# Front of a fused kernel: bias seed as three bf16 products, experts' bias into the accumulator tile, LSTM four iterations later

### What does this kernel compute?

```python
# 1 spiking layer, a scan over T
ut = a * (ut - st) + (1.0 - a) * (wx_t + st @ Vz)
st = spike_boxcar(ut - THRESHOLD)
# 2 experts on the spikes
for e in range(E):
    h = relu(xs @ W1[e] + b1[e])
    ye = h @ W2[e] + b2[e]
    y = y + (e_sorted == e)[:, None] * ye
out = scatter_add(y * p_sorted[:, None])
x = x + out
# 3 LSTM on x, a scan over T
a = x_t @ Wx + b + prev_h @ Wh
i, f, o = sigmoid(a[:, :H]), sigmoid(a[:, H:2*H]), sigmoid(a[:, 2*H:3*H])
g = tanh(a[:, 3*H:])
next_c = f * prev_c + i * g
next_h = o * tanh(next_c)
# 4
x = x + transformer(hs)
```

### What does the change do?

- The LSTM's bias `bx` (4x128, float32) is split by GpSimd at the start into three bf16 parts, and its seed is three bf16 products in three successive iterations, in place of one float32 product.
- The experts' bias product `b2 x gateT` is made in iterations 8 and 11, with the accumulator's layout, into the PSUM tile of the experts' results, and VectorE adds it to `acc`. In iteration 29 `acc` is only transposed.
- Each LSTM step runs four iterations later (`LAG`), the last four steps in a block 10. Blocks 0 to 2 and 8 to 10 are written out, and 3 to 7 are the loop.
- The input products are made one an iteration, and the seeds stand in other iterations: bank 1 in 6 to 8 (bias) and 9 to 12 (input), bank 0 in 22 to 24 (bias), 30, 31 and 0, 1 of the next block (input). Before: 5, 8, 11 and 20, 30, 31.

```diff
+LAG = 4
+        pick_bf = sb("pick_bf", [4, SG * 4 * B], BF16)
+        bxp = sb("bxp", [4, 3, 128], BF16)
+        bxr = sb("bxr", [4, 128])
...
-        def lstm_of(b):
-            return not whole(b) or b >= 2
+        def step_of(b, j):
+            return (b - 2) * BS + j - LAG
+
+        def lstm_of(b, j):
+            return not whole(b) or 0 <= step_of(b, j) < T
 
         def blocks(eng, body):
-            body(0)
-            body(1)
-            with eng.Fori(2, NB) as b:
+            for b in range(3):
                 body(b)
-            body(NB)
-            body(NB + 1)
+            with eng.Fori(3, NB) as b:
+                body(b)
+            for b in range(NB, NB + 3):
+                body(b)
 
         UP0 = 4
+        B2_AT = (8, 11)
...
                         if e:
                             pe.wait_ge(acc_ok, (c * E + e - 1) * CTILES + i + 1)
+                            if e == i + 1:
+                                pe.wait_ge(b2_ok, c * CTILES + i + 1)
...
+                if j in B2_AT:
+                    i = B2_AT.index(j)
+                    pe.wait_ge(gateT_ok, c + 1)
+                    pe.wait_ge(acc_ok, (c * E + i) * CTILES + i + 1)
+                    pe.matmul(p_tile[i][:, 0:128], gateT[:, i, :], b2[:], start=True, stop=True).then_inc(b2_mm, 1)
                 if j == 29:
                     pe.wait_ge(acc_ok, (c * E + E) * CTILES)
                     for i in range(CTILES):
-                        pe.matmul(p_y[:, i * 128:(i + 1) * 128], acc[:, i, :], ident[:], start=True, stop=False)
-                        last = pe.matmul(p_y[:, i * 128:(i + 1) * 128], b2[:], gateT[:, i, :], start=False, stop=True)
+                        last = pe.transpose(p_y[:, i * 128:(i + 1) * 128], acc[:, i, :], ident[:])
                     last.then_inc(out_mm, 1)
 
-            def seed_bias(k):
-                pe.matmul(p_gates[k][:], bx[:], pick_gate[:], start=True, stop=False, skip_group_check=True)
+            def seed_bias(k, part):
+                pe.matmul(p_gates[k][:], bxp[:, part, :], pick_bf[:], start=(part == 0), stop=False, skip_group_check=True)
...
             def lstm_seeds(b, j):
-                if lstm_of(b):
-                    if j == 5:
-                        seed_bias(1)
-                    if j in (8, 11):
-                        for g in (0, 1) if j == 8 else (2, 3):
-                            seed_input(b - 2, 1, g)
+
+
+                first, second = LAG + 2, LAG + SG + 2
+                if not whole(b) or 2 <= b <= NB + 1:
+                    if first <= j < first + 3:
+                        seed_bias(1, j - first)
+                    if first + 3 <= j < first + 7:
+                        seed_input(b - 2, 1, j - first - 3)
+                    if j < 2:
+                        seed_input(b - 2, 0, 2 + j)
                 if moe_of(b):
-                    if j == 20:
-                        if whole(b) and b == 1:
+                    if second <= j < second + 3:
+                        if whole(b) and b == 1 and j == second:
                             pe.wait_ge(in_lstm, 16 * 5)
                             pe.wait_ge(start_ok, 1)
-                        seed_bias(0)
-                    if j in (30, 31):
+                        seed_bias(0, j - second)
+                    if j >= BS - 2:
                         pe.wait_ge(x1_ok, b)
-                        for g in (0, 1) if j == 30 else (2, 3):
-                            seed_input(b - 1, 0, g)
+                        seed_input(b - 1, 0, j - BS + 2)
...
+                            if e == i + 1:
+                                dve.wait_ge(b2_ok, c * CTILES + i + 1)
                             dve.scalar_tensor_tensor(acc[:, i, :], y, g, acc[:, i, :], ALU.mult, ALU.add).then_inc(acc_ok, 1)
+                if j in B2_AT:
+                    i = B2_AT.index(j)
+                    dve.wait_ge(b2_mm, c * CTILES + i + 1)
+                    dve.wait_ge(acc_ok, (c * E + i) * CTILES + i + 1)
+                    dve.tensor_tensor(acc[:, i, :], acc[:, i, :], p_tile[i][:, 0:128], ALU.add).then_inc(b2_ok, 1)
...
                     split(whp, wh[:], whr[:])
+                    link(pool.tensor_copy(pick_bf[:], pick_gate[:]))
+                    split(bxp, bx[:], bxr[:])
                     pool.nop().then_inc(start_ok, 1)
```

More of the change, by code:

```diff
@@ L127, in front @@
             sem("h_mm"), sem("h_ok"), sem("y_mm"), sem("acc_ok"), sem("out_mm"), sem("x1_ok"))
+        b2_mm, b2_ok = sem("b2_mm"), sem("b2_ok")
         gates_mm, th_ok, pr_ok, cell_ok, tc_ok = (
@@ L263, in lstm_seeds @@
             def lstm_seeds(b, j):
-                if lstm_of(b):
-                    if j == 5:
-                        seed_bias(1)
-                    if j in (8, 11):
-                        for g in (0, 1) if j == 8 else (2, 3):
-                            seed_input(b - 2, 1, g)
+                first, second = LAG + 2, LAG + SG + 2
[6 more added lines that the diff above has]
+                        seed_input(b - 2, 0, 2 + j)
                 if moe_of(b):
-                    if j == 20:
-                        if whole(b) and b == 1:
+                    if second <= j < second + 3:
+                        if whole(b) and b == 1 and j == second:
                             pe.wait_ge(in_lstm, 16 * 5)
                             pe.wait_ge(start_ok, 1)
-                        seed_bias(0)
-                    if j in (30, 31):
+                        seed_bias(0, j - second)
+                    if j >= BS - 2:
                         pe.wait_ge(x1_ok, b)
-                        for g in (0, 1) if j == 30 else (2, 3):
-                            seed_input(b - 1, 0, g)
+                        seed_input(b - 1, 0, j - BS + 2)
             def lstm_mm(b, j):
-                t = (b - 2) * BS + j
+                t = step_of(b, j)
+                s = (j - LAG) % BS
                 for ready, k, parts in ((h1_ok, 0, (0, 1, 2)), (h2_ok, 1, (0, 1)), (h3_ok, 2, (0,))):
@@ L286, in lstm_mm @@
                         for g in range(4):
-                            col = (j % SG * 4 + g) * B
-                            last = pe.matmul(p_gates[j // SG][:, col:col + B], whp[:, w, g * 128:(g + 1) * 128], hp[:, k, :],
+                            col = (s % SG * 4 + g) * B
+                            last = pe.matmul(p_gates[s // SG][:, col:col + B], whp[:, w, g * 128:(g + 1) * 128], hp[:, k, :],
                                              start=False, stop=(k == 2), skip_group_check=True)
@@ L300, in body @@
                 for j in range(BS):
-                    if lstm_of(b):
+                    if lstm_of(b, j):
                         lstm_mm(b, j)
@@ L328, in lstm_gates @@
             def lstm_gates(b, j):
-                t = (b - 2) * BS + j
+                t = step_of(b, j)
+                s = (j - LAG) % BS
                 act.wait_ge(gates_mm, t + 1)
-                act.activation(th[:, 0:4 * B], p_gates[j // SG][:, j % SG * 4 * B:(j % SG + 1) * 4 * B], ACT.Tanh).then_inc(th_ok, 1)
+                act.activation(th[:, 0:4 * B], p_gates[s // SG][:, s % SG * 4 * B:(s % SG + 1) * 4 * B], ACT.Tanh).then_inc(th_ok, 1)
                 act.wait_ge(cell_ok, t + 1)
@@ L428, in hidden @@
             def hidden(b, j):
-                t = (b - 2) * BS + j
-                o, to = th[:, 2 * B:3 * B], h[:, j % 2, :]
+                t = step_of(b, j)
+                o, to = th[:, 2 * B:3 * B], h[:, (j - LAG) % 2, :]
                 dve.wait_ge(tc_ok, t + 1)
@@ L535, in copies @@
             def copies(b, j):
-                t = (b - 2) * BS + j
+                t = step_of(b, j)
                 pool.wait_ge(hfull, t + 1)
-                pool.tensor_tensor(hs[:].rearrange("p (b t) -> p b t", t=T)[:, :, bass.ds(t, 1)], h[:, j % 2, :].unsqueeze(2),
+                pool.tensor_tensor(hs[:].rearrange("p (b t) -> p b t", t=T)[:, :, bass.ds(t, 1)], h[:, (j - LAG) % 2, :].unsqueeze(2),
                                    halves[:, 0:B].unsqueeze(2), ALU.mult).then_inc(hs_ok, 1)
@@ L547, in body @@
                     split(whp, wh[:], whr[:])
+                    link(pool.tensor_copy(pick_bf[:], pick_gate[:]))
+                    split(bxp, bx[:], bxr[:])
                     pool.nop().then_inc(start_ok, 1)
-                if lstm_of(b):
-                    for j in range(BS):
+                for j in range(BS):
+                    if lstm_of(b, j):
                         copies(b, j)
```

### What did one profiled run look like?

The page is one execution under the profiler, slowest core; times in us unless marked ns, Lnnn a source line. Parts: engine busy times, 40 slices in busy tenths (PEclk is TensorE's granted clock), DMA queues, the critical chain, the costliest instruction groups (busy, mean ns, idle before and its releaser), DMA issues.

```text
span 2503.7 us, 100933 instructions
## 1 busy us (share of the span) xinstructions
PE 2210.1 (88%) x38761; PEld 1662.1 (66%) x38761; DVE 1925.7 (77%) x6272; ACT 1474.2 (59%) x3309; POOL 1285.1 (51%) x1346
## 2 busy tenths in 40 slices
PE   5888889886499999999999999999999999999995
PEld 3766677665266766766666666766766666666663
DVE  4666667655488888888888888888888888888882
ACT  1222222222267777777777777777777777777774
POOL 3000000000366666666666666666666666666661
PEclk9655555555699999999999999999999999999997
DMA  2000000000300001100011000100011000110000
GB/s 69 2 3 3 3 3 2 3 2 2 100 28 28 26 23 58 34 26 22 26 59 32 24 26 26 61 28 26 22 29 65 22 26 26 32 32 26 26 22 21
DMA packets 44965, 68.48 MB, mean 27 GB/s; under 512 B 14804, under 2 KB 22668, under 8 KB 43664
## 3 DMA queue, kind: packets, MB, share of 16 engines
q1 hardware_dynamic: 43648, 65.42, 8.5%
q10 hardware_dynamic: 1168, 1.06, 0.1%
HBM read 21.37 MB, written 1.05 MB: 9 GB/s over the span
## 4 chain that ended last, share of the span: by engine, by line
PE 32%; DVE 17%; ACT 12%; issue 11%; DVEq 1%; POOL 1%; ACTq 1%; SPq 0%; DMA 0%; POOLq 0%
PE p_qk L787 6%; PE p_b L895 4%; PE p_so L859 4%; PE p_so L881 4%; PE p_a L911 3%; PE p_v L798 3%; DVE t_smax L1162 3%; PE p_a L822 2%; ACT t_qT L1001 2%; DVE t_sinp L1138 2%; PE p_v L911 2%; DVE t_ssub L1166 2%; ACT L1071 2%; DVE t_nv L1191 2%; PE p_so L873 1%
## 5 line engine op out<-in xcount | busy, mean ns | idle before, releaser
L1257 POOL TENSOR_TENSOR t_cosp<-t_cosp,t_sinp 128x512 f32<-128x512 f32 x384 | 497.2, 1303 | 126.3 <-DVE t_sinp L1138 126.2
L1263 POOL TENSOR_TENSOR t_qkn<-t_cosp,t_rn 128x512 f32<-128x512 f32 x384 | 392.1, 1042 | 284.8 <-DVE t_rn L1156 284.8
L787 PE MATMUL p_qk<-t_wqkv,t_xs 128*128 (+1 forms) x768 | 365.8, 599 | 19.9 <-DMA t_wqkv<-in_wqkv 17.5
L538 POOL TENSOR_TENSOR hs<-h,halves 128x8 f32 (+1 forms) x256 | 53.5, 209 | 551.1 <-DVE h L434 551.1
L1135 DVE TENSOR_TENSOR t_cosp<-p_qk,t_tab 128x512 f32<-128x512 f32 x384 | 263.4, 686 | 93.6 <-ACT t_sq L979 61.1
L288 PEld LDWEIGHTS p_gates<-hp,whp 128*128 128x128 bf16 x6144 | 197.0, 105 | 161.5 <-DVE hp L432 122.4
L1286 POOL TENSOR_TENSOR t_prob<-t_prob,t_pinv 128x512 f32<-128x512 f32 x192 | 200.1, 1042 | 184.4 <-DVE t_pinv L1175 184.4
L288 PE MATMUL p_gates<-hp,whp 128*128 128x8 bf16 x6144 | 211.4, 169 | 94.2 <-DVE hp L432 82.4
L1010 ACT ACTIVATE t_prob<-t_ssub 128x512 f32<-128x512 f32 x192 | 121.0, 630 | 238.5 <-DVE t_ssub L1166 238.5
L787 PEld LDWEIGHTS p_qk<-t_wqkv,t_xs 128*128 128x128 f32 x768 | 146.9, 192 | 124.8 <-issue 110.5
L331 ACT ACTIVATE th<-p_gates 128x32 f32<-128x32 f32 x256 | 50.4, 197 | 297.4 <-PE p_gates L288 297.4
(11 more groups left out here) (176 smaller groups left out, 5202.7 us busy)
## 6 DMA issues: line engine op xcount, KB each, us to landing
t_vp<-t_vn SPq DMA_DIRECT2D x192, 192.0 KB, 2.4
t_wqkv<-in_wqkv SPq DMA_DIRECT2D x6, 1536.0 KB, 8.1
t_vp<-t_vn SPq DMA_DIRECT2D x192, 32.0 KB, 2.0
t_wo<-in_wo SPq DMA_DIRECT2D x6, 512.0 KB, 3.9
t_w<-in_w SPq DMA_DIRECT2D x6, 342.0 KB, 3.2
w<-in_e_w SPq DMA_DIRECT2D x2, 1024.0 KB
t_w<-in_w SPq DMA_DIRECT2D x6, 171.0 KB
xT<-in_xT SPq DMA_DIRECT2D x4, 256.0 KB, 5.6
```

Of the source, the lines that this page charges most:

```text
L787: pe.matmul(p_qk[j][:], xs[:, j * 128:(j + 1) * 128], wqkv[:, bass.ds(base, QK)], start=True, stop=True).then_inc(qk_mm, 1)
L1257: pool.tensor_tensor(cosp[:, j, :], cosp[:, j, :], sinp[:, j, :], ALU.add).then_inc(add_ok, 1)
L1263: pool.tensor_tensor(qkn[:, j, :].rearrange("p (h d) -> p h d", d=HD), cosp[:, j, :].rearrange("p (h d) -> p h d", d=HD), rn[:, j, :].unsq ...
```

### How long did it take before?

| | |
|---|---|
| median of 3 runs | 2502.23 us (2502.08 to 2505.84) |
| the profiled execution | 2505.53 us, span 2503.7 us, mean granted clock 0.881 |
| busy in the span | PE 2210.1 us (88%), DVE 1925.7 (77%), ACT 1474.2 (59%), POOL 1285.1 (51%) |
| 380 to 460 us, front: busy of 80 us | PE 70.52, weight loads 55.96, DVE 54.36, ACT 22.46, POOL 7.13; granted clock 0.54 |
| 1400 to 2503 us, transformer | granted clock 0.98 |
| LSTM tanh of the gates | 256 in all, the last begins at 645.4 us |

### What was expected?

Bound: the LSTM round's 1.97 us floor, or TensorE at the lower clock where matmul work is more. Six full blocks save 9 us, blocks 1, 8, 9 5, a loop turn 2, the lag loses 4: 2490 us, range 2478 to 2501.

### Did it help?

The kernel needs nearly the same time, 0.3% less.

| | before | after |
|---|---|---|
| median | 2502.15 us (2499.50 to 2506.31, 6 runs) | 2494.85 us (2492.80 to 2499.27, 6 runs) |
| ratio after to before | | 0.997, 95% interval 0.9957 to 0.9984 |
| span of the profiled execution | 2503.7 us | 2495.0 us |
| last LSTM tanh begins | 645.36 us | 637.70 us |

The account below looks back on a forecast made before the run.

Parts of the forecast that it names:

- Iteration 29 falls to about 2.0 us, 1.8 saved: Iteration 29 of a block: 3.81 us with four float32 products, about 2.0 with two transposes, 1.8 us saved.
- The bf16 seed at iterations 22 to 24 saves 0.7 us a block: Iterations 22 to 24: three bf16 bias products at 0.45 us each cost about 0.8 in all, 0.7 us saved.
- Iterations 6 to 12 cost 1.5 us more a block: Iterations 6 to 12: about 5.5 us of products, only two iterations with 0.40 slack, iteration 5's unused: 1.5 us more.
- The other side: Iterations 6 to 12 without slack, experts' accumulation wait shows: 3 us more a block, 18 us, 2508 us; slower given 0.07.
- The last iteration of a block loses 0.5 us with one input product: Last iteration of a block: one input product fewer saves about 0.5 us, as two took 1.06.
- One loop turn fewer gives perhaps 2 us: Loop over the blocks in the front: one turn fewer saves perhaps 2 us.
- The lag loses 8 us at the end and gets 4 back, net 4 lost: Four added LSTM-only iterations cost 8 us; block 2's first four, without the LSTM, save about 4: net 4 lost.
- Blocks 1, 8 and 9 give 5 us: Blocks 1, 8 and 9 of the front, with more slack, save 5 us.

### Why was the prediction right in the time, but not in all of its steps?

The prediction was 2490 us, range 2478 to 2501, faster. Measured: 2494.85 us, ratio 0.997 (0.9957 to 0.9984). The direction and the range held; the size was 7.3 us in place of 12.

**Main cause of the gain.** Two things, each measured alone. Moving the experts' bias product out of iteration 29, which also lets two float32 products with the identity become two transposes, is worth 8.6 us: with that part alone put back, the changed kernel took 2503.46 us, ratio 1.0012 (1.0002 to 1.0021). Iteration 29 fell from 3.81 to 1.96 us, where the LSTM's own round is the floor; about 1.2 us of that is paid back in iterations 6 to 12, which took 18.4 us in block 3 of the changed kernel and 17.2 with the two bias products back in iteration 29. The transposes alone were not run; an estimate from these rows is that they are the gain (0.69 us for two, against 0.73 for each product with the identity: 0.8 us a block) and that moving the bias products about breaks even. The traces of this pair show 6.4 us of the 8.6: the last tanh began at 644.05 and 637.70 us. Writing block 2 out of the loop is worth 5.3 us: the kernel before with only this took 2496.56 us, ratio 0.998 (0.9971 to 0.999). Against them stands one loss, the new places of the LSTM's bias seed: with the old float32 product back in its old iterations the changed kernel took 2487.71 us, 7.1 less. -8.6 - 5.3 + 7.1 = -6.8, beside the -7.3 measured; the parts need not add exactly, and the lag, worth 1.8 us inside the noise, is not in the sum.

**Step by step.**

- *Iteration 29 falls to about 2.0 us, 1.8 saved.* Right: 1.96, 1.85 saved.
- *The bf16 seed at iterations 22 to 24 saves 0.7 us a block.* The direction was right, the size not: 11.61 us before and about 11.3 after, 0.3 saved, since the three products cost 1.2 us there and not 0.8. With all three in one iteration they took 0.46 us each (1.39 us for three, from the first start to the next LSTM step), which is near the 0.45 of the forecast, and 0.61 less than the float32 product; but a product on its own among others cost more: iteration 22 went from 2.23 to 2.88 us and 24 from 1.97 to 2.49. Only the one in 23 was free (1.97 to 2.00).
- *Iterations 6 to 12 cost 1.5 us more a block.* This is the step that failed. These and iteration 5 cost 2.5 us more (18.19 before, 20.71 after, at the lower clock). The forecast saw that the idle 0.4 us of iteration 5 would go unused, but not what the 2.07 us float32 product there had hidden: VectorE's computation of the router's gate. With the product gone TensorE reached the gate's transposes early and waited: once in the whole front before (0.9 us), 8 times after (5.5 us). The wait is 0.64 us of the 1.0 that the forecast missed in a block; most of the rest is that a bf16 product on its own took 0.53 to 0.56 us, not 0.45. With the float32 seed back in iteration 5, iterations 5 to 8 took 9.79 us in place of 10.88, and TensorE waited only once in the front.
- *The other side: the new wait of the experts' accumulation shows, 3 us a block.* It did not come: in the loop blocks (139 to 498 us) no wait of TensorE for `acc` stands in the trace. The wait that showed was the one for `gate`, and the miss was 1.0 us a block.
- *The last iteration of a block loses 0.5 us with one input product.* Wrong in its reason. It did fall, from 5.5 to 5.0 us, but fell as far (5.05, 4.77, 5.15, 4.85) where only block 2 was written out and both products stayed; and with two products and no lag it took 4.87 on average. The idle time at the loop's turn absorbed the product: 2.63 us idle after one product, 2.18 after two, on average over four turns. The price was read too high as well: two products hold TensorE for 0.86 us (from 461.68 to the next step at 462.54 in the kernel before); the 1.06 of the row overlaps that step.
- *One loop turn fewer gives perhaps 2 us.* Undersized. The end of the block written out took 2.39 us in place of 5.49, so 3.1 us, and the other turns became shorter by 0.4 to 0.7 us each. The latter is seen but not explained. The kernel with only this took 5.3 us less.
- *The lag loses 8 us at the end and gets 4 back, net 4 lost.* Both terms were right. The 32 LSTM-only iterations of 1.99 us at the end grew by four (7.9 us), and the first four of block 2 took 3.9 us in place of 8.0. But the net was not a loss of 4: without the lag the kernel took 2496.67 us, 1.8 more and inside the interval. The trace shows where the lag earns its keep: without the lag the last two iterations of block 1 took 4.1 us in place of 2.1, since four input products stand there in place of two (and the clock had fallen ahead of them, at 68.3 us in place of 70.2), and iteration 2 took 2.35 in place of 2.03 in each loop block.
- *Blocks 1, 8 and 9 give 5 us.* 7.0 in the two traces, but mostly by luck. Block 1 alone gave 5.9. Of these, 2.5 us in iterations 6 to 15 came from the clock: see the last section. Its last three iterations fell by 4.2 us, from 7.2 to 3.0; yet with only block 2 written out, and so with the same TensorE program in block 1 as before, they took 5.1, since the clock fell later (at 78.7 us in place of 71.9). So some 2.1 us there are the clock's too, and about 2.4 of the 7.0 are the change's.

By the blocks of the two traces: the five loop blocks gave 2.0 us in place of 7.5, block 2 with its loop turn and its first four iterations 6.2 in place of 7.5, blocks 1, 8 and 9 gave 7.0 in place of 5, and the end lost 7.9 in place of 8. That is 7.3 in place of 12. The sum came this near because the loop turn and the clock in block 1 gave more than forecast.

**What stays open.** Two kernels that are shorter by their rows were not so by their times. With the three bf16 products together in iterations 5 and 20, each of those took 0.61 us less than with the float32 product, 14 times in blocks 2 to 8, yet these blocks together took only 3.5 us less and the kernel took 2488.63 us against 2487.71. With all seven products of bank 1 two iterations earlier, so that two of them fall into idle time, blocks 2 to 8 took 3.3 us less and the median stayed (2494.59 against 2494.85). Both traces have a longer block 1, by 3.3 and 2.1 us in iterations 6 to 15, where TensorE's program is the same as in the kernels they are compared with: so much comes and goes with the moment at which TensorE gets its higher clock (59.2 and 55.4 us in these two, 49.7 in the kernels beside them), and not with the change. The first also has a lower granted clock in the rest of the front (0.53 against 0.54 over 560 us; 0.01 of that is 11 us at 2.4 in place of 1.2 GHz). Whether that follows from where the work stands was not settled, nor whether the timed runs share what these single traces show.

### What carries over to other kernels?

Before a long instruction is split or moved, look at what ends the wait behind it: here a 2.07 us product in iteration 5 covered the time that another engine needed, and three cheaper ones, from the next iteration on, cost more. When two recurrences share an in-order engine, count the idle time iteration by iteration: a product of 0.5 us put into an iteration with as much idle time was free, and the same product in the next one cost its full length. A product with the identity whose result is not accumulated on is a candidate for a transpose (here 0.69 us for two in place of 1.45), and a loop's turn should be priced from the trace (here some 3 us) like any instruction.

### What did the runs show of the hardware?

TensorE ran most of the front at the lower of its two clocks although it was busy: 466.55 of 560 us, with the granted clock at 0.52, after the change (the window's row, columns: length, busy us of PE, weight loads, DVE, ACT, POOL, then the granted clock).

```profile
80.00:640.00 560.00, 466.55 (x7684) 372.07 (x7684) 363.74 (x2399) 153.26 (x637) 52.95 (x254) 0.52 0.01 3
```

A granted clock of 1.00 in a window row is not always a measured one. For 44 to 58 us of the kernel before the row says 1.00, but the same three products of the experts took 0.80 us at 49.15, as long as under a granted 0.50 later, and 0.49 at 59.30. The trace has no clock entry ahead of 58.22 us, and the row counts such a stretch as 1.00; the first entry, 1.00 at 58.22, agrees with the products:

```profile
44.00:58.00 14.00, 12.19 (x80) 9.24 (x79) 6.68 (x39) 3.68 (x8) 0.00 (x0) 1.00 0.00 1
```

```profile
49.15 0.80 PE L230 MATMUL p_h<-chunk,w1p 128*128 128x256 bf16 x3
...
59.30 0.49 PE L230 MATMUL p_h<-chunk,w1p 128*128 128x256 bf16 x3
```

In the changed kernel the first entry stands at 49.74 us, and the products took 0.80 us at 47.73 and 0.49 at 51.47: fast 8 us earlier. This is the 2.5 us of iterations 6 to 15 of block 1 (13.6 before, 11.1 after). In the changed kernel and the four others that have its TensorE program up to there, the same iterations took 11.1, 10.9, 11.1, 13.2 and 14.4 us, so it can't be counted as a merit of the change. The Trainium skill, page "TensorE: Matmul & The Clock Gate", section "Seeing it yourself", warns that the clock's trace events have been seen to be unreliable; here the entries that the trace has agree with the lengths of the products, and what misleads is a window ahead of the first entry.

Three 512-column bf16 products in a row at the granted 0.50 began 0.40 and 0.43 us apart (361.67, 362.07 and 362.50, with the three bias products in one iteration), and the next step's first product began 0.56 us after the last of them: 0.46 on average. The same page, section "Wait — 56ns, not 53.3ns?", gives 426.7 ns from start to start for 512 columns at 1.2 GHz; the trace's 0.43 agrees, and its 0.40 is a little less.

The turn of a loop left TensorE idle for 1.9 to 2.9 us with nothing to wait for that the profile shows, in every kernel here; with block 2 written out its end had none.
